# Expert stages of a four-layer network: routing rewritten, weights loaded by expert, rows kept for the combine

## The chip, the cores and the metric

One core of a Trainium2 chip runs the whole program. The metric is the time of one execution on the device in microseconds (us), the median of the runs. The profile is of one execution; its span goes from the first to the last instruction.

## The reference, cut to what matters

Input are 8 rows of 512 tokens with 256 features, 4096 tokens in all. A first layer (attention with two Fourier mixings) is followed by an expert layer, a state-space layer (Mamba) and the same expert layer again. The change touches the two expert layers alone:

```python
logits = xt @ gate_w.T + gate_b                      # xt: layernormed tokens [4096, 256], 8 experts
top_v, top_i = jax.lax.top_k(logits, TOP_K)          # TOP_K = 2
h0 = jnp.einsum('td,ehd->eth', xt, w0) + b0[:, None, :]      # H = 512
h1 = jnp.einsum('td,ehd->eth', xt, w1) + b1[:, None, :]
act = h0 * jax.nn.silu(h1)
out_all = jnp.einsum('eth,edh->etd', act, w2) + b2[:, None, :]
w = jax.nn.softmax(top_v, axis=-1)[:, :, None]
out = (w * sel).sum(axis=1)                          # sel: the rows of the two chosen experts
x = x + 0.5 * out
```

## The kernel before

The program is four stages, one behind the other, with a barrier of all engines between blocks (`end_turn`): `attention_stage`, `moe_stage` ("moe1"), `mamba_stage`, `moe_stage` again ("moe2"). An expert stage has a routing block (`moe_route`), a block that computes (`moe_experts`), and in moe2 a third block that adds the weighted expert rows to x and writes the output (`moe_combine`); behind moe1 the Mamba stage does that itself.

Tokens lie on 128 partitions in NT = 32 columns. **Routing** goes in one line. SP loads x in four groups of 8 columns (`xn`, 1 MB each), with 11 small tables behind the first. DVE does the whole layernorm of a group in `dve_layernorm`: statistics (L85), their aggregation (L88), the variance plus epsilon (L90), a wait for the power that POOL takes (L100), and the scaling of 8 tiles in place (L93). SP then stores the group as `normed_rows` (L1335) for later gathers; behind the four stores it loads all expert weights (L1337, three transfers of 4 MB and three of biases) and waits for them. PE transposes the normalized tiles in groups of four columns (L113), ACT copies them from PSUM (L1356), and PE makes the logits (L1469) with the tokens as the stationary operand and the gate weights, 8 columns wide, as the moving one: 16 products per group of four columns. DVE then ranks the experts of each token by comparing all 8 x 8 pairs (L1379 to L1385), makes gates (L1392 to L1396), and from counts that PE makes (L1474, L1475) the slot of each pair of token and expert (L1399 to L1419). Slots are sorted into 71 tiles of 128 rows, each of one expert. The table of which token stands in which slot is made in 8 chunks of 8 columns: DVE makes for each chunk a one-hot of the row in the tile (L1426, which lies in the buffer of `x_t`) and one of the tile (L1427), multiplied by the code of the token (L1429), all f32, and PE sums 8 products of them into PSUM (L1479). Two buffers of each are used in turn. DVE ends with the gate weights (L1431, L1432), the expert of each tile (L1436 to L1439) and the tables of integers (L1441 to L1448).

**Experts**: for each of the 71 tiles POOL gathers 128 rows (L1515), PE transposes them (L1597), makes `h1` and `h0` (L1602), transposes the hidden rows (L1611) and makes the output (L1619); DVE adds biases (L1580, L1584, L1572), ACT copies from PSUM and takes silu (L1546, L1561, L1552), POOL multiplies (L1532) and scatters the result into `pair_rows` (L1520). PE and DVE read the tile's expert from the table into a register (L1625, L1576), and the address of the weights is worked out from it. Row i of the loop transposes tile i+1, makes h1 of tile i, transposes the hidden rows of tile i-1, makes h0 of i and the output of i-1.

**Combine**: in 8 groups SP loads x (L1658, 0.5 MB) and the two expert rows of each token (L1659, 1 MB); DVE adds (L1675), and ACT stores (L1666).

## Time and profile before

| | |
|---|---|
| three runs | 3347.97, 3360.52, 3362.09 us |
| median | 3360.52 us |
| the profiled execution | 3352.96 us |
| its span | 3351.2 us |
| mean granted TensorE clock | 0.897 |
| busy in the span | PE 2753.6, DVE 2115.3, ACT 1243.5, POOL 1203.8 us |

Busy is the sum over an engine's instructions; instructions that overlap count once. It says how much an engine has to do, not what a stage waits for: the stages follow each other behind barriers, so each is to be read alone.

### The profile page before, as it was taken

Reading aid. Unit: us, or ns where it says so; the run is one execution under the profiler, and the core shown is the slowest. Engines: PE = TensorE matmul, PEld = TensorE weight load, DVE = VectorE, ACT = ScalarE, POOL = GpSimd, SP = SyncE. Lnnn points to the kernel's source line nnn. Section 1 sums busy time; section 2 is a strip of 40 time slices with the busy share of each in tenths; the row PEclk is TensorE's granted clock in tenths of the full one; section 3 lists DMA queues with packets and bytes.
Section 4 is the critical chain, followed back from the end, with each engine's and each line's share of the span. In section 5 each row is a group of like instructions: output and inputs, shape, how many; then the busy total and the mean of one; then the engine's idle time right before and its main releaser. Section 6 shows DMA issues by size and latency. Waiting matters only on the chain. (4 is left out here: it accounts for less than half of the span.)

```text
span 3351.2 us, 33843 instructions
## 1 busy us (share of the span) xinstructions
PE 2753.6 (82%) x10476; PEld 1425.6 (43%) x10476; DVE 2115.3 (63%) x2819; ACT 1243.5 (37%) x2088; POOL 1203.8 (36%) x691
## 2 busy tenths in 40 slices
PE   5788888898569999957788888888878657999992
PEld 3233334333555555523333343433334237555551
DVE  2777777775463323225989889899989966223234
ACT  1354444455102222225555455554555310222220
POOL 2111222211115555402543444443534620455551
PEclk7799899999559999968999999999999885999996
DMA  4433223330441111120000000000000026111115
GB/s 87 52 45 52 39 36 42 45 39 14 164 171 45 45 45 45 38 82 19 0 19 7 19 26 0 25 0 25 7 0 7 0 81 251 38 45 45 45 43 212
DMA packets 96479, 167.54 MB, mean 50 GB/s; under 512 B 14036, under 2 KB 68436, under 8 KB 94676
## 3 DMA queue, kind: packets, MB, share of 16 engines
q1 hardware_dynamic: 76408, 123.74, 14.8%
q0 software_dynamic: 13632, 37.24, 3.6%
q10 hardware_dynamic: 6272, 4.46, 0.5%
q8 instruction: 89, 1.46, 0.2%
q14 instruction: 78, 0.64, 0.1%
HBM read 100.40 MB, written 39.58 MB: 42 GB/s over the span
## 5 line engine op out<-in xcount | busy, mean ns | idle before, releaser
L862 POOL TENSOR_TENSOR mamba_drive<-mamba_dtx,mamba_b_bc 128x1280 f32<-128x1280 f32 x128 | 461.9, 3609 | 676.2 <-ACT mamba_b_bc L952 643.6
L988 DVE TENSOR_TENSOR_SCAN mamba_state<-mamba_decay,mamba_drive 128x2048 f32<-128x2048 f32 x128 | 574.9, 4492 | 70.6 <-POOL mamba_drive L862 38.5
L1602 PE MATMUL moe_h<-moe_w,moe_xs_t 128*128 x1136 | 538.1, 597 | 0.0
L1175 PE MATMUL mamba_ya<-mamba_state,mamba_ident 128*128 128x512 f32 x1024 | 487.0, 620 | 0.9 <-PEq L62 0.9
L449 DVE TENSOR_REDUCE att_negmax<-att_ring 128x1 f32<-128x512 f32 x512 | 346.6, 687 | 160.0 <-PE att_ring L577 148.4
L944 ACT ACTIVATE mamba_decay<-mamba_padded,mamba_a_neg 128x511 f32<-128x511 f32 x512 | 327.4, 712 | 144.9 <-DVE mamba_state L988 144.2
L397 ACT ACTIVATE att_probs<-att_st 128x512 f32<-128x512 f32 x512 | 288.5, 598 | 248.9 <-PE att_st L602 130.5
L1175 PEld LDWEIGHTS mamba_ya<-mamba_state,mamba_ident 128*128 128x128 f32 x1024 | 204.3, 200 | 235.9 <-issue 228.6
L1532 POOL TENSOR_TENSOR moe_hid<-moe_up,moe_sil 128x512 f32<-128x512 f32 x142 | 179.2, 1262 | 330.6 <-issue 312.1
L994 DVE TENSOR_TENSOR mamba_state<-mamba_state,mamba_cb 128x2048 f32<-128x2048 f32 x128 | 289.7, 2263 | 9.9 <-PE mamba_cb L1102 9.9
L1619 PE MATMUL moe_opx<-moe_w,moe_hid_t 128*128 x1136 | 282.2, 391 | 1.5 <-ACT moe_hid_t L1552 1.5
L1619 PEld LDWEIGHTS moe_opx<-moe_w,moe_hid_t 128*128 128x128 f32 x1136 | 204.3, 189 | 132.8 <-issue 110.8
L602 PE MATMUL att_st<-att_q,att_k 98*128 98x512 bf16 x512 | 205.5, 405 | 66.0 <-ACT att_probs L397 42.8
L1602 PEld LDWEIGHTS moe_h<-moe_w,moe_xs_t 128*128 128x128 f32 x1136 | 195.7, 192 | 139.3 <-issue 139.2
L1580 DVE TENSOR_TENSOR moe_z<-moe_h,moe_b 128x512 f32<-128x512 f32 x142 | 98.2, 692 | 232.2 <-PE moe_h L1602 232.2
L1584 DVE TENSOR_TENSOR moe_up<-moe_h,moe_b 128x512 f32<-128x512 f32 x142 | 98.2, 692 | 205.8 <-PE moe_h L1602 205.8
L577 PE MATMUL att_ring<-att_k,att_q 96*128 96x512 bf16 x512 | 206.6, 407 | 20.4 <-DMA att_k<-att_part 11.0
L1515 POOL DMA_INDIRECT moe_xs<-normed_rows,moe_token_of x142 | 148.2, 1044 | 194.8 <-SPq L1508 150.6
L1546 ACT COPY moe_xs_t<-moe_tpx 128x256 f32<-128x256 f32 x142 | 52.9, 372 | 435.0 <-PE moe_tpx L1597 435.0
L1102 PE MATMUL mamba_cb<-mamba_bc,mamba_pick 96*128 96x512 bf16 x128 | 51.2, 400 | 192.0 <-DVE mamba_state L994 157.4
L1561 ACT ACTIVATE moe_sil<-moe_z 128x512 f32<-128x512 f32 x142 | 89.3, 629 | 315.6 <-DVE moe_z L1580 315.6
L1572 DVE TENSOR_TENSOR moe_ys<-moe_opx,moe_b 128x256 f32<-128x256 f32 x142 | 60.3, 425 | 185.5 <-PE moe_opx L1619 185.5
(232 smaller groups left out, 3860.1 us busy)
## 6 DMA issues: line engine op xcount, KB each, us to landing
moe_w<-in_w SPq DMA_DIRECT2D x6, 4096.0 KB
att_q<-att_part SPq DMA_DIRECT2D x48, 256.0 KB, 8.7
att_k<-att_part SPq DMA_DIRECT2D x48, 256.0 KB, 8.1
moe_xn<-x_rows SPq DMA_DIRECT2D x8, 1024.0 KB, 8.1
normed_rows<-moe_xn SPq DMA_DIRECT2D x8, 1024.0 KB, 5.1
moe_b<-in_b SPq DMA_DIRECT2D x4, 2048.0 KB
mamba_expert_rows<-pair_rows SPq DMA_DIRECT2D x16, 512.0 KB, 4.4
moe_pair<-pair_rows SPq DMA_DIRECT2D x8, 1024.0 KB, 13.6
```

What stands on the lines that cost most here:

```text
L397: nc.scalar.activation(probs[:, u % NPR, :], st[:, u % 2, :], ACT.Exp, scale=DH ** -0.5).then_inc(t["probs_ready"], 1)
L449: nc.vector.tensor_reduce(negmax[:, g, i // TT, i % TT:i % TT + 1], bank(("scores", u)), axis=AX.X, op=ALU.max, negate=True).then_inc(t["r ...
L577: nc.tensor.matmul(bank(("scores", u)), source["q"][0:96, hh, q * P:(q + 1) * P], source["k"][0:96, hh, :], start=True, stop=True).then_in ...
L602: nc.tensor.matmul(st[:, u % 2, :], cur["k"][0:98, hh, kb * P:(kb + 1) * P], cur["q"][0:98, hh, :], start=True, stop=True).then_inc(t["st_ ...
L862: nc.gpsimd.tensor_tensor(drive[:, m % 2, :, 0:TP], source["dtx"][:, :, 0:TP], over_blocks(b_bc[:, m % 2, :], TP), ALU.mult).then_inc(t["d ...
L944: last = nc.scalar.activation(decay[:, m % 2, i, 1:], source["dt"][:, i, 1:], ACT.Exp, scale=a_neg[:, i, m % NS:m % NS + 1])
L988: nc.vector.tensor_tensor_scan(flat(state[:, n % NSLOT, :, :]), flat(decay[:, n % 2, :, :]), flat(drive[:, n % 2, :, :]), 0.0, ALU.mult, A ...
L994: nc.vector.tensor_tensor(state[:, n % NSLOT, :, :], state[:, n % NSLOT, :, :], over_blocks(cb[:, :]), ALU.mult).then_inc(t["read_ready"], 1)
L1175: last = nc.tensor.matmul(ya_banks[i], ident[:, :], state[:, n % NSLOT, i, :], start=False, stop=end_group)
L1532: nc.gpsimd.tensor_tensor(hid[:, i % 2, :], up[:, i % 2, :], sil[:, i % 2, :], ALU.mult).then_inc(t["hid_ready"], 1)
L1602: last = nc.tensor.matmul(out[:, i % 2, :], xs_t[:, i % 2, c, :], wgt[:, c, bass.ds(e * HID, HID)], start=(c == 0), stop=(c == DC - 1))
L1619: last = nc.tensor.matmul(op[:, 0:D], hid_t[:, i % 2, c, :], w2[:, c, bass.ds(e * D, D)], start=(c == 0), stop=(c == HC - 1))
```

## The change

- SP loads x into `x_rows`, which is kept through the stage; `moe_combine` adds to it and no longer loads x.
- DVE takes only the statistics. POOL makes the power and one more small product (`shift`). The scaling is split: ACT does five tiles of each group of eight, POOL three, into a buffer `normed` of two groups. ACT issues the stores of the normalized rows, and waits for the one of two groups before.
- The gate products are turned round: the gate weights, padded to 32 columns, are the stationary operand, and four groups of 512 tokens go to four strips of 32 partitions of one PSUM bank, twice. ACT copies the result, and PE transposes it back (8 transposes).
- The two best experts are found by maximum, equality and a falling rank, twice, instead of 64 comparisons; the gates come from one exponential of the difference.
- The slot tables are BF16 with the 8 columns of a chunk innermost. The code is split in two parts, by column (DVE) and by lane (ACT multiplies), so the table product is 144 columns wide; the stationary operand and the moving one are read with a step of 8 elements. The marks for the counts are BF16 too.
- Weights and biases lie by expert in `w_all` and `b_all`. `normed`, `x_t` and `l_t` live in the half of `w_all` that belongs to experts 4 to 7. SP loads experts 0 to 3 in the routing block and 4 to 7 in the experts' block, where it then waits expert by expert and raises `weights_upto`; PE waits before each tile for `weights_upto` to be above the tile's expert, a register's value.

```diff
+def load_expert(nc, sp, w, w_all, b_all, big, e):
+
+    sp.dma_start(w_all[:, e * WE:(e + 1) * WE], w["w_all"][:, e * WE:(e + 1) * WE]).then_inc(big[f"weights_loaded{e}"], 16)
+    sp.dma_start(b_all[:, e * BE:(e + 1) * BE], w["b_all"][e * BE:(e + 1) * BE].partition_broadcast(P)).then_inc(big[f"weights_loaded{e}"], 16)
...
+    n_normed, n_x_t = 2 * GT * D, QUAD * DC * S
+    normed = late[:, 0:n_normed].rearrange("p (k q d) -> p k q d", k=2, q=GT)
+    x_t = late[:, n_normed:n_normed + n_x_t].rearrange("p (s c n) -> p s c n", s=QUAD, c=DC)
+    l_t = late[:, n_normed + n_x_t:n_normed + n_x_t + 2 * S].rearrange("p (h n) -> p h n", h=2)
+    logit, mark_rank, is_first, is_second = [sb(n, [P, NT, E], F32) for n in ("logit", "mark_rank", "is_first", "is_second")]
...
+    def chunk_of(x, c, n):
+
+        return x[:, :, :].rearrange("p k q -> p (k q)")[:, c * CH:(c + 1) * CH].rearrange("p (a j) -> p a j", a=1).broadcast_to([P, n, CH])
...
+                sp.dma_start(x_rows[:, g * GT:(g + 1) * GT, :], token_major(x_d[g * GT * P:(g + 1) * GT * P, :])).then_inc(x_loaded[g], 16)
                 if g == 0:
...
-            for g in range(NT // GT):
-                sp.wait_ge(t["norm_ready"], g + 1)
-                sp.dma_start(token_major(normed_d[g * GT * P:(g + 1) * GT * P, :]), xn[:, g * GT:(g + 1) * GT, :]).then_inc(big["rows_stored"], 16)
-            for dst, src in large:
-                sp.dma_start(dst, src).then_inc(big["weights_loaded"], 16)
-            sp.wait_ge(big["weights_loaded"], 16 * len(large))
-            sp.wait_ge(big["rows_stored"], 16 * (NT // GT))
+            for e in range(E // 2):
+                load_expert(nc, sp, w, w_all, b_all, big, e)
...
+            for g in range(NGROUP):
+                k = g % 2
+                pool.wait_ge(t["var_ready"], g + 1)
+                nc.gpsimd.tensor_tensor(rstd[:, g, :], vareps[:, g, :], neghalf[:, :], ALU.pow).then_inc(t["rstd_ready"], 1)
+                pool.wait_ge(t["rstd_ready"], 2 * g + 1)
+                nc.gpsimd.tensor_tensor(shift[:, g, :], negmean[:, g, :], rstd[:, g, :], ALU.mult).then_inc(t["rstd_ready"], 1)
+                if g >= 2:
+                    pool.wait_ge(rows_stored[g - 2], 16)
+                    pool.wait_ge(t["tr_done"], 2 * DC * (g - 1))
+                for q in BY_POOL:
+                    nc.gpsimd.tensor_scalar(normed[:, k, q, :], x_rows[:, g * GT + q, :], mv[:, g, q, 0:1], rstd[:, g, q:q + 1],
+                                            ALU.subtract, ALU.mult).then_inc(t["pool_normed"], 1)
...
+            def take_transposed(j):
                 for c in range(DC):
-                    act.wait_ge(t["tr_done"], DC * g + c + 1)
-                    if g >= 2:
-                        act.wait_ge(t["logit_done"], g - 1)
-                    nc.scalar.copy(x_t[:, g % 2, c, :], tp[:, DC * (g % 2) + c, :]).then_inc(t["xt_ready"], 1)
-            act.wait_ge(t["shift_ready"], 1)
-            nc.scalar.activation(gates[:, :, :], logit[:, :, :], ACT.Exp).then_inc(t["exp_ready"], 1)
+                    act.wait_ge(t["tr_done"], DC * j + c + 1)
+                    if j >= QUAD:
+                        act.wait_ge(t["quad_done"], 1)
+                    nc.scalar.copy(x_t[:, j % QUAD, c, :], tp[:, DC * (j % 2) + c, :]).then_inc(t["xt_ready"], 1)
...
+            def store_normed(g):
+                act.wait_ge(t["act_normed"], len(BY_ACT) * (g + 1))
+                act.wait_ge(t["pool_normed"], len(BY_POOL) * (g + 1))
+                act.dma_start(token_major(normed_d[g * GT * P:(g + 1) * GT * P, :]), normed[:, g % 2, :, :]).then_inc(rows_stored[g], 16)
+
+            for g in range(NGROUP):
+                k = g % 2
+                act.wait_ge(t["rstd_ready"], 2 * g + 2)
+                if g >= 2:
+                    act.wait_ge(rows_stored[g - 2], 16)
+                    act.wait_ge(t["tr_done"], 2 * DC * (g - 1))
+                for q in BY_ACT:
+                    nc.scalar.activation(normed[:, k, q, :], x_rows[:, g * GT + q, :], ACT.Identity, scale=rstd[:, g, q:q + 1],
+                                         bias=shift[:, g, q:q + 1]).then_inc(t["act_normed"], 1)
+                if g:
+                    take_transposed(2 * g - 2)
+                store_normed(g)
+                if g:
+                    take_transposed(2 * g - 1)
+            take_transposed(2 * NGROUP - 2)
+            take_transposed(2 * NGROUP - 1)
+            for half in range(2):
+                act.wait_ge(t["quad_done"], half + 1)
+                nc.scalar.copy(l_t[:, half, :], lp[:, half, :]).then_inc(t["lt_ready"], 1)
...
+            act.wait_ge(t["r_loaded"], 16 * len(small))
+            for c in range(CHUNKS):
+                act.wait_ge(t["one_ready"], c + 1)
+                if c >= 2:
+                    act.wait_ge(t["chunk_done"], c - 1)
+                nc.scalar.activation(in_pair[:, c % 2, 1, :, :].rearrange("p n j -> p (n j)"), in_one[:, c % 2, :, :].rearrange("p n j -> p (n j)"),
+                                     ACT.Copy, scale=code_lane[:, c * CH // NT:c * CH // NT + 1]).then_inc(t["lane_ready"], 1)
+            for g in range(NGROUP):
+                act.wait_ge(rows_stored[g], 16)
...
+                for q in range(GT):
+                    last = nc.vector.bn_stats(stats[:, g, q, :], x_rows[:, g * GT + q, :])
+                link(last)
+                for q in range(GT):
+                    last = nc.vector.bn_aggr(mv[:, g, q, :], stats[:, g, q, :])
+                link(last)
+                link(nc.vector.tensor_scalar(negmean[:, g, :], mv[:, g, :, 0], -1.0, None, ALU.mult))
+                nc.vector.tensor_scalar(vareps[:, g, :], mv[:, g, :, 1], EPS, None, ALU.add).then_inc(t["var_ready"], 1)
...
+                last = nc.vector.tensor_tensor(
+                    logit[:, half * HALF:(half + 1) * HALF, :].rearrange("p (j q) e -> p j q e", q=TT),
+                    tp[:, half, :].rearrange("p (q j e) -> p j q e", q=TT, j=QUAD)[:, :, :, 0:E],
+                    gate_b[:, :].rearrange("p (a b e) -> p a b e", a=1, b=1).broadcast_to([P, QUAD, TT, E]), ALU.add)
...
-            nc.vector.tensor_tensor(ahead[:, :, :, :], others, mine, ALU.is_gt)
...
-            link(nc.vector.tensor_reduce(rank[:, :, :], ahead[:, :, :, :], axis=AX.X, op=ALU.add))
...
+            for mark, peak in ((is_first, top), (is_second, second)):
+                link(nc.vector.tensor_reduce(peak[:, :], logit[:, :, :], axis=AX.X, op=ALU.max))
+                link(nc.vector.tensor_tensor(mark_rank[:, :, :], logit[:, :, :], per_token(peak[:, :]), ALU.is_equal))
+                link(nc.vector.tensor_tensor(mark_rank[:, :, :], mark_rank[:, :, :], per_expert(fall[:, :]), ALU.mult))
+                link(nc.vector.tensor_reduce(best[:, :], mark_rank[:, :, :], axis=AX.X, op=ALU.max))
+                link(nc.vector.tensor_tensor(mark[:, :, :], mark_rank[:, :, :], per_token(best[:, :]), ALU.is_equal))
+                if mark is is_first:
+
+                    link(nc.vector.scalar_tensor_tensor(logit[:, :, :], is_first[:, :, :], -3.0e38, logit[:, :, :], ALU.mult, ALU.add))
+            nc.vector.tensor_tensor(chosen[:, :, :], is_first[:, :, :], is_second[:, :, :], ALU.add).then_inc(t["chosen_ready"], 1)
+            nc.vector.tensor_tensor(second[:, :], second[:, :], top[:, :], ALU.subtract).then_inc(t["gap_ready"], 1)
...
                 if c >= 2:
...
+                nc.vector.tensor_tensor(in_one[:, c % 2, :, :], tiles[:, :, :], chunk_of(slot_tile, c, NTILE), ALU.is_equal).then_inc(t["one_ready"], 1)
+                nc.vector.tensor_tensor(in_row[:, c % 2, :, :], lanes[:, :, :], chunk_of(slot_row, c, P), ALU.is_equal)
+                dve.wait_ge(t["one_ready"], c + 1)
+                nc.vector.tensor_tensor(in_pair[:, c % 2, 0, :, :], in_one[:, c % 2, :, :], chunk_of(code_tile, c, NTILE),
+                                        ALU.mult).then_inc(t["pair_ready"], 1)
...
+            link(nc.vector.tensor_scalar(coded[:, :], of_lane, -1.0, None, ALU.add))
+            nc.vector.tensor_scalar(spare[:, :], of_lane, 0.0, None, ALU.is_equal)
+            link(nc.vector.scalar_tensor_tensor(coded[:, :], of_tile, 2.0 * P, coded[:, :], ALU.mult, ALU.add))
...
+                g, second_part = j // 2, j % 2
+                pe.wait_ge(t["act_normed"], len(BY_ACT) * g + sum(q < TT * (second_part + 1) for q in BY_ACT))
+                pe.wait_ge(t["pool_normed"], len(BY_POOL) * g + sum(q < TT * (second_part + 1) for q in BY_POOL))
...
+            def gate_quad(half):
+                pe.wait_ge(t["xt_ready"], DC * QUAD * (half + 1))
+                for c in range(DC):
+                    for s in range(QUAD):
+                        last = nc.tensor.matmul(lp[32 * s:32 * s + 32, half, :], gate_w[:, c, :], x_t[:, s, c, :],
+                                                start=(c == 0), stop=(c == DC - 1))
+                last.then_inc(t["quad_done"], 1)
+
+            for j in range(2 * NGROUP):
+                transpose_group(j)
+                if j == QUAD:
+                    gate_quad(0)
+            gate_quad(1)
+            for half in range(2):
+                pe.wait_ge(t["lt_ready"], half + 1)
...
+                    last = nc.tensor.transpose(tp[:, half, q * P:(q + 1) * P], l_t[:, half, q * P:(q + 1) * P], ident[:, :])
+                last.then_inc(t["back_done"], 1)
...
+                pe.wait_ge(t["pair_ready"], c + 1)
+                pe.wait_ge(t["lane_ready"], c + 1)
                 for j in range(CH):
-                    last = nc.tensor.matmul(tp[:, 0, 0:NTILE], in_row[c % 2][:, j, :], in_tile[:, c % 2, j, :],
+                    last = nc.tensor.matmul(lp[:, 0, 0:2 * NTILE], in_row[:, c % 2, :, j],
+                                            in_pair[:, c % 2, :, :, j].rearrange("p k n -> p (k n)"),
                                             start=(c == 0 and j == 0), stop=(c == CHUNKS - 1 and j == CH - 1))
...
+
+        @block.sync
+        def _(sp):
+            for e in range(E // 2, E):
+                load_expert(nc, sp, w, w_all, b_all, big, e)
+            for e in range(E):
+                sp.wait_ge(big[f"weights_loaded{e}"], 32)
+                sp.sem_inc(big["weights_upto"], 1)
...
-                nc.vector.tensor_tensor(z[:, i % 2, :], h1[:, i % 2, :], b1[:, bass.ds(e * HID, HID)], ALU.add).then_inc(t["z_ready"], 1)
+                nc.vector.tensor_tensor(z[:, i % 2, :], h1[:, i % 2, :], b_all[:, bass.ds(e * BE + HID, HID)], ALU.add).then_inc(t["z_ready"], 1)
...
-            def up_product(i, e, out, wgt, done):
+            def up_product(i, e, out, at, done):
                 for c in range(DC):
-                    last = nc.tensor.matmul(out[:, i % 2, :], xs_t[:, i % 2, c, :], wgt[:, c, bass.ds(e * HID, HID)],
+                    last = nc.tensor.matmul(out[:, i % 2, :], xs_t[:, i % 2, c, :], w_all[:, bass.ds(e * WE + at + c * HID, HID)],
...
+                pe.wait_ge(big["weights_upto"], e + 1)
...
-                sp.dma_start(x[:, tiles, :], token_major(x_d[g * S:(g + 1) * S, :])).then_inc(loaded[g], 16)
...
-                dve.wait_ge(loaded[g], 32)
+                dve.wait_ge(loaded[g], 16)
```

In the order of the program PE's routing before reads (moe_tp and moe_lp are PSUM, moe_x_t is the copy of the transposed tiles, and from L1479 on it is the row one-hot):

```order
L1450 UNCONDITIONAL_BRANCH
L113 MATMUL moe_tp<-moe_ident,moe_xn 128x128 x16
L1469 MATMUL moe_lp<-moe_gate_w,moe_x_t 128x8 x8
L113 MATMUL moe_tp<-moe_ident,moe_xn 128x128 x8
...
L1474 MATMUL moe_cum<-moe_chosen,moe_before 128x256
L1475 MATMUL moe_tot<-moe_chosen,moe_ones 128x256
L1479 MATMUL moe_tp<-moe_in_tile,moe_x_t 128x72 x64
```

and now, where moe_w_all stands for normed, x_t and l_t:

```order
L1513 MATMUL moe_tp<-moe_ident,moe_w_all 128x128 x40
L1521 MATMUL moe_lp<-moe_w_all,moe_gate_w 32x512 x8
L1513 MATMUL moe_tp<-moe_ident,moe_w_all 128x128 x24
L1533 MATMUL moe_tp<-moe_ident,moe_w_all 128x128 x8
L1537 MATMUL moe_cum<-moe_chosen,moe_before 128x256
L1538 MATMUL moe_tot<-moe_chosen,moe_ones 128x256
L1543 MATMUL moe_lp<-moe_in_pair,moe_in_row 128x144 x64
```

The gate products shrink from 64 groups of two to two groups of eight, each of 512 columns, and the back transposes come behind them. ACT in the routing block, before:

```order
L1349 UNCONDITIONAL_BRANCH
L1356 COPY moe_x_t<-moe_tp 128x512 x16
L1358 ACTIVATE moe_gates<-moe_logit 128x256
L1324 UNCONDITIONAL_BRANCH
L1540 UNCONDITIONAL_BRANCH
```

and now:

```order
L1384 ACTIVATE moe_w_all<-moe_x_rows,moe_ln_shift,moe_ln_rstd 128x256 x5
L1375 DMA normed_rows<-moe_w_all 128x8x256
L1370 COPY moe_w_all<-moe_tp 128x512 x2
...
L1370 COPY moe_w_all<-moe_tp 128x512 x6
L1395 COPY moe_w_all<-moe_lp 128x512 x2
L1397 ACTIVATE moe_exp_d<-moe_second 128x32
L1403 ACTIVATE moe_in_pair<-moe_in_one,moe_code_lane 128x576 x8
```

ACT has 20 scalings, four DMA issues, two copies and eight multiplications of the table more, in the order in which they stand. POOL at the start of moe1's routing now reads:

```order
L1353 TENSOR_TENSOR moe_ln_rstd<-moe_ln_vareps,moe_ln_neghalf 128x8
L1355 TENSOR_TENSOR moe_ln_shift<-moe_ln_negmean,moe_ln_rstd 128x8
L1360 ISA
L1360 TENSOR_SCALAR moe_w_all<-moe_x_rows,moe_ln_mv,moe_ln_rstd 128x256 x3
L1353 TENSOR_TENSOR moe_ln_rstd<-moe_ln_vareps,moe_ln_neghalf 128x8
```

The ISA instruction reloads POOL's library; it stands before L334 in the kernel before too, and in moe1 alone of the two expert stages.

## Rows read from the trace of the kernel before

**Rows 1.** Busy time by window; columns: us, busy and count of each engine, granted clock, DMA share, GB/s.

```profile
868.00:978.00 110.00, 68.91 (x324) 67.66 (x324) 71.24 (x174) 9.81 (x17) 6.80 (x6) 0.52 0.64 244
1000.00:1412.00 412.00, 412.00 (x1499) 239.55 (x1498) 123.03 (x205) 101.07 (x205) 225.80 (x201) 1.00 0.14 43
2743.00:2853.00 110.00, 68.66 (x324) 67.40 (x324) 71.23 (x174) 9.79 (x17) 6.79 (x6) 0.52 0.64 243
```

**Rows 2.** Timeline, start and length in us: moe1's routing, first load and layernorm.

```profile
868.62 0.39 SPq L1329 DMA_DIRECT2D moe_xn<-x_rows  x1
...
874.72 2.71 DVE L85 BATCH_NORM_STATS2 moe_ln_stats<-moe_xn 128x6 f32<-128x256 f32 x8 [10.08 <-DMA moe_xn<-x_rows]
...
880.14 2.67 DVE L93 TENSOR_SCALAR moe_xn<-moe_xn,moe_ln_mv,moe_ln_rstd 128x256 f32<-128x256 f32 x8 [1.83 <-POOL moe_ln_rstd L100]
```

**Rows 3.** Timeline, PE in moe1's routing and, last, in the attention stage.

```profile
890.93 1.97 PE L113 MATMUL moe_tp<-moe_ident,moe_xn 128*128 128x128 f32 x8 [2.38 <-DVE moe_xn L93]
892.69 3.42 PE L1469 MATMUL moe_lp<-moe_gate_w,moe_x_t 128*128 128x8 f32 x16
...
948.55 27.59 PE L1479 MATMUL moe_tp<-moe_in_tile,moe_x_t 128*128 128x72 f32 x128 [9.66 <-DVE moe_in_tile L1429]
```

```profile
602.60 0.64 PE L613 MATMUL att_ob<-att_probs,att_v 128*32 128x256 f32 x8
```

**Rows 4.** ACT and POOL instructions near the new ones, by line: busy, mean ns, idle.

```profile
L918 ACT ACTIVATE mamba_residual<-mamba_x_in,mamba_shift_r,mamba_scale_r 128x256 f32<-128x256 f32 x32 | 16.6, 588 | 4.9 <-DVE mamba_out L1061 4.9
L1356 ACT COPY moe_x_t<-moe_tp 128x512 f32<-128x512 f32 x32 | 18.8, 586 | 128.5 <-PE moe_tp L113 128.5
L1532 POOL TENSOR_TENSOR moe_hid<-moe_up,moe_sil 128x512 f32<-128x512 f32 x142 | 179.2, 1262 | 330.6 <-issue 312.1 <-DVE moe_up L1584 18.4
```

**Rows 5.** Timeline, DVE in moe1's routing from the logits on.

```profile
924.63 0.29 DVE L1371 TENSOR_TENSOR moe_logit<-moe_lp,moe_gate_b 128x128 f32<-128x128 f32 x1 [17.32 <-PE moe_lp L1469]
...
930.16 2.29 DVE L1383 TENSOR_TENSOR moe_tie<-moe_tie,moe_lower 128x2048 bf16<-128x2048 bf16 x1
932.48 1.23 DVE L1384 TENSOR_TENSOR moe_ahead<-moe_ahead,moe_tie 128x2048 bf16<-128x2048 bf16 x1
...
936.47 0.28 DVE L1388 TENSOR_SCALAR moe_chosen<-moe_rank 128x256 f32<-128x256 f32 x1
...
938.99 0.42 DVE L1399 COPY moe_per_tile<-moe_tot 128x256 f32<-128x256 f32 x1 [0.19 <-PE moe_tot L1475]
...
945.81 1.23 DVE L1426 TENSOR_TENSOR moe_x_t<-moe_lane,moe_slot_row 128x1024 f32<-128x1024 f32 x1
946.95 0.75 DVE L1427 TENSOR_TENSOR moe_in_tile<-moe_number,moe_slot_tile 128x576 f32<-128x576 f32 x1
...
971.95 0.42 DVE L1431 TENSOR_TENSOR moe_picked<-moe_is_first,moe_gates 128x256 f32<-128x256 f32 x1
...
977.75 0.20 DVE L1448 TENSOR_SCALAR moe_token_of<-moe_token_of 128x72 int32<-128x72 int32 x1
```

**Rows 6.** What SP waited for, in total, times, longest.

```profile
SPq L1324 <- DMA moe_b<-in_b: 85.6, 2, 42.8
```

**Rows 7.** Timeline, start of moe1's experts.

```profile
982.77 0.69 PE L1597 MATMUL moe_tpx<-moe_ident,moe_xs 128*128 128x128 f32 x2 [6.64 <-DMA moe_xs<-normed_rows,moe_token_of]
```

**Rows 8.** Timeline, one tile of the experts' loop.

```profile
1081.72 0.38 PE L1597 MATMUL moe_tpx<-moe_ident,moe_xs 128*128 128x128 f32 x2
1081.93 1.88 PE L1602 MATMUL moe_h<-moe_w,moe_xs_t 128*128 x4
...
1087.76 0.38 PE L1597 MATMUL moe_tpx<-moe_ident,moe_xs 128*128 128x128 f32 x2
```

**Rows 9.** Timeline, the combine of moe2.

```profile
3299.80 0.38 SPq L1658 DMA_DIRECT2D moe_xc<-x_rows  x1
...
3306.61 3.38 DVE L1675 SCALAR_TENSOR_TENSOR moe_xc<-moe_pair,moe_weight,moe_xc 128x256 f32<-128x256 f32 x8 [14.32 <-DMA moe_pair<-pair_rows]
...
3343.58 3.38 DVE L1675 SCALAR_TENSOR_TENSOR moe_xc<-moe_pair,moe_weight,moe_xc 128x256 f32<-128x256 f32 x8 [3.12 <-DMA moe_pair<-pair_rows]
```

217 lines of the change are left out of this document (91 added, 126 removed).

## The prediction

> **What bounds the kernel now.** I read the windows first, to see which engine fills which stage. Between 1000 and 1412 us PE is busy in all 412.00 us at a granted clock of 1.00, which is the 2.4 GHz level [rows 1]: the experts' loop is bound by PE, 6.04 us from one tile to the next [rows 8], and its products stay as they are. In each of the two routing blocks PE has 69 and DVE 71 of 110 us, and the granted clock is 0.52, hardly above the 1.2 GHz level [rows 1]: there nothing is full, and a chain of single steps sets the time. The timeline then gives the milestones of that chain in moe1. The first load is issued at 868.62 [rows 2]; the second half of the logits comes at 924.63 (+0.29), after DVE stood 17.32 us for PE; `chosen` ends at 936.75; the counts are read at 938.99; the first chunk of the slot table starts at 945.81; the last table ends at 977.95 [rows 5]. That is 56.3, 11.8, 2.2, 6.8 and 32.1 us, together 109.3. moe2 has the same busy times [rows 1], so every term of routing counts twice.
>
> The waits say that the loads of weights are not the end of this chain: SP waits 42.8 us for them in each stage [rows 6]; it can begin when the fourth group is scaled and stored. The first is at 882.81, and one takes 8.1 (2.71 of statistics, 0.85 behind them, 1.83 for POOL, 2.67 of scaling [rows 2]), so that is 907 and some 5 for the store and the issues, the wait ends near 955, and DVE works until 978 [rows 5]. The combine of moe2 is another case: DVE takes 3.38 us per half group and stands 3.12 us for DMA ahead of the last, and from the first group to the last start there are seven periods in 36.97 us, 5.28 each, for 0.5 MB of x, 1 MB of pairs and 0.5 MB of output [rows 9]. It is bound by traffic.
>
> **The change, part by part** (one routing stage, in the order of the chain).
>
> *1, until the logits.* Statistics are ready 9.7 us after the first load: 874.72, 2.71 and the aggregation, up to the power at 880.14 - 1.83 = 878.31 [rows 2]. The power (under 1.83) and the small products make it 12. From there ACT has the most work per group of eight: five scalings as long as L918's, 16.6/32 = 0.52, four copies of 0.59 [rows 4] and a DMA issue of some 0.4, as SP's first [rows 2]: 5.4 us. POOL has the power and three scalings of half of L1532's width, 0.7 each from its 1262 ns [rows 4]: 4.0. DVE has 3.8. Four groups take 21.6, group 1's data come some 4 us late because its load stands behind the first load's tables, and the first gate quad stops the copies for some 3: +41. The gate quad is the term with the least evidence. It is 16 instructions of 512 f32 columns, as a f32 product is two instructions (L1479's 64 are 128 in the trace [rows 3]). Four instructions of that width take 1.88 at the high level [rows 8], so 16 one behind the other take 7.5, and 15 at the low level. But eight of 256 columns into four strips of 32 partitions took 0.64 [rows 3], where as many columns took 1.88: the strips run side by side. So I take 3.8 for a quad, and keep 15 as its upper bound. A copy (0.6), back transposes at the pace of L113's 1.97 for eight instructions [rows 3] (1.0 of them exposed) and the addition bring it to 48. The 17.3 us in which DVE waited for 3.42 us of gate products per group of four columns [rows 3] go. **Saved: 56.3 - 48 = 8.3.**
>
> *2, logits to chosen.* Ten operations that lead to each other, of 256 elements, at 0.42 and a link, and one of two inputs more: 5.5, against 11.8 with the long ones of 2048 elements (2.29 each) [rows 5]. **6.3.**
>
> *3, chosen to slots.* The gate arithmetic stood beside the counts; now only PE's two bf16 products are there, some 1.0, and the same 6.8 behind: 7.8 against 9.0. **1.2.**
>
> *4, slot table and tail.* Before, the 128 instructions of L1479 take 27.59 us, 3.45 per chunk [rows 3], more than DVE's 1.23 + 2 x 0.75 [rows 5]. Now a bf16 product is one instruction instead of two: 64 of them, 144 columns wide. L1602's f32 instructions pass 512 columns in 0.47 at the high level [rows 8], so 0.94 at the low one and 0.26 for 144: at that pace a chunk takes 2.1, the upper bound. At one column per cycle of 1.2 GHz it takes 8 x 0.12 = 1.0, which I take, as the 72 columns of L1479's instruction had 0.2155. DVE's three operations are all bf16. L1384, all bf16, took 1.23 for 2048 elements; L1383, which has one f32 operand, took 2.29 [rows 5]. At the first rate 1024 and two times 576 elements are 0.62 + 2 x 0.36 and 0.1 for the link: 1.45 a chunk; at the second, 2.6. ACT's multiplication, 0.65 from the 586 of 512 elements [rows 4], goes beside it. I take DVE's 1.45: 11.5, and a tail of 5.1, as one multiplication and two reductions leave the one before (971.95 to 977.95 [rows 5]). 16.6 against 32.1. **15.5.**
>
> Per stage 31.3, twice 62.6.
>
> Here a page speaks against the change. Both operands of the new product are read with a step of 8 bf16 elements, 16 bytes; no product in the rows above is read that way with a known price. The Trainium skill (Advanced Engine Details and Errata, Memory Cachelines) says that SBUF has cachelines of 16 bytes and that a different line for each access costs a penalty. By that rule the sum would be that of the first rival, 3299 instead of 3288.
>
> *5, the start of the experts' loop.* SP now issues 8 loads for experts 4 to 7 there, 9 MB, while POOL gathers the first rows. PE starts 982.77 - 977.95 = 4.8 us behind the routing, 6.64 of waiting for the gather [rows 7]. Eight issues of 0.4 are hidden by it. Beside the traffic I take +2 a stage, **+4**, at most +20 in all (none where the gathers' packets get through).
>
> *6, per tile.* PE gets one wait on a register's value and one step more of address arithmetic, ahead of products that keep it full [rows 8]. Its queue runs ahead of the engine, so I take 0.02 x 142 tiles, **+3**, between 0 and 14 (0.1 each).
>
> *7, combine.* 1.5 MB a group instead of 2: 5.28 x 0.75 = 3.96, above DVE's 3.46. Seven periods save 9.2, and the first arrives about 1 earlier: **-10.5**, between 8 and 13. Keeping x in SBUF costs nothing, as no engine does anything for it.
>
> *8, POOL's library* is loaded again before L1360, in moe1 alone. No row shows its price. Below it is nothing, if it runs in POOL's wait for the statistics; above I set twice the 1.83 that DVE waited for POOL's power [rows 2]. **+1.5**, 0 to 3.6.
>
> The stores move from SP's queue to ACT's; the first weights now run beside them, and group 2's scaling waits for store 0. It is issued near +15 and wanted near +26: 11 us for 1 MB, so nothing is charged. If it were late, ACT and then PE would stand.
>
> Sum: -62.6 + 4 + 3 - 10.5 + 1.5 = -64.6. The profiled execution took 3352.96, 7.6 below the median of the runs. That gives 3288.4; I predict **3288**.
>
> **The rivals.**
> A. *The strided reads double the product*: it takes 0.26 instead of 0.12, the upper bound above, PE has 2.1 a chunk, DVE waits for it, and eight chunks take 8 x 0.65 = 5.2 longer in each stage: **3299**. For it: no product of the rows is read with this step. Against: were it dearer than 2.1, PE would still have less than the 3.45 of before. (This is the page's rule as a mechanism.) Chance 0.18.
> B. *DVE's bf16 does not get L1384's rate*, because one operand is spread over the middle dimension: 2.6 a chunk, 1.2 x 8 x 2 = 19: **3307**. L1383's 2.29 speaks for it, its f32 operand against. 0.10.
> C. *The strips run one after the other, or POOL's scaling of a group takes over 5.4.* The second quad alone is 11 longer, less what quad 0 hides: +10 a stage, **3308**. 0.07.
> D. *The weights' traffic holds the gathers or the stores*: +20 in a stage or both, **3328**. 0.04.
> E. *The other side: the wait on a register in PE's loop is not hidden.* PE's instructions behind it can't be prepared until the value is compared, and weight loads that overlap now stand bare. It has to cost 65/142 = 0.46 us per tile to eat all gains; at 0.6 the time is 3288 + 82 = **3373** (the forecast has 0.02 in it). Against it: the waits there now don't show, since PE is busy in all 412 us [rows 1]. 0.04.
> That the change does only part of what it says would show as C: DVE's 2.67 per group is taken away in any case.
>
> **How the numbers follow.** Forecast 0.57, A 0.18, B 0.10, C 0.07, D 0.04, E 0.04. The likeliest case alone gives 3288. Its open costs go from about -14 (a quicker start: no 4 us of late data, quads hidden; combine at 13) to +15 (gathers, tiles). Down I go to 3264, where also steps 2 and 4 come 5 us shorter a stage. Up, B and C must be in: 3318. The bound of a difference, 0.5%, is 17 us: faster is under 3343.7. All but E are: 0.94 faster, 0.02 the same (D and B together), 0.04 slower.
>
> **What would show it.** In the profile of after: the routing stages last 76 to 80 us instead of 109; logits near +48; `chosen` 5.5 behind; eight chunks at 1.45 with DVE hardly idle; L1543 at 0.12 each (0.24 is A); L1521's 16 in 3.8 (15 is C); the tile period still 6.04 (6.5 and more is E); combine groups 3.9 to 4.0 apart. Wrong would be a routing above 95, or any period of tiles above 6.15, which outweighs the whole combine.

## The result and the profile after

The changed kernel takes 3318.74 us, the median of four runs (3313.29 to 3321.67), against 3359.77 of the kernel before, run beside it: a ratio of 0.9886, with an interval of 0.987 to 0.9903. It is faster, by 41 us where 72 were forecast (3360 - 3288), and the time lies 0.7 above the upper end of the range. The profiled execution has a span of 3317.5 against 3351.2. The two spans differ by 33.7 us, where the sum said 64.6.

The prediction took its sum off the profiled execution of before, 3352.96, which lies 7 us below the median of the runs. Off the median, 3359.77, the same sum gives 3295, and its range would have ended near 3325. So which side of the range's end the time falls on hangs on the base. That the sum promised too much does not: it is too large by 24 us by the medians and by 31 by the spans. What follows goes by the spans.

The windows of the kernel after show the same two kinds of stage as [rows 1] (columns: us; busy and count of PE, PEld, DVE, ACT, POOL; granted clock; DMA share; GB/s):

```profile
870.00:964.00 94.00, 36.12 (x170) 21.56 (x170) 42.50 (x145) 25.84 (x47) 22.14 (x23) 0.58 0.52 193
886.00:913.00 27.00, 5.73 (x27) 4.68 (x25) 10.98 (x54) 4.59 (x9) 7.63 (x8) 0.56 1.04 411
1000.00:1400.00 400.00, 400.00 (x1456) 232.67 (x1455) 119.40 (x199) 97.39 (x198) 219.92 (x197) 1.00 0.14 44
```

The experts' loop is as full as before. In routing PE has 36 us of work instead of 69 and DVE 43 instead of 71, but the block is only 16 of its 109 us shorter. The second line is the reason to be looked for: for 27 us in the middle of routing no compute engine has more than 11 us of work, and the DMA engines are full.

The timeline of moe1's routing after (start, length; in brackets the idle time before, and what ended it) has the milestones of [rows 2], [rows 3] and [rows 5]. DVE:

```profile
876.73 2.71 DVE L1414 BATCH_NORM_STATS2 moe_ln_stats<-moe_x_rows 128x6 f32<-128x256 f32 x8 [10.01 <-DMA moe_x_rows<-x_rows]
886.00 2.71 DVE L1414 BATCH_NORM_STATS2 moe_ln_stats<-moe_x_rows 128x6 f32<-128x256 f32 x8 [5.47 <-DMA moe_x_rows<-x_rows]
...
929.81 0.29 DVE L1425 TENSOR_TENSOR moe_logit<-moe_tp,moe_gate_b 128x128 f32<-128x128 f32 x1 [0.41 <-PE moe_tp L1533]
...
935.17 0.42 DVE L1440 TENSOR_TENSOR moe_chosen<-moe_is_first,moe_is_second 128x256 bf16<-128x256 f32 x1
...
949.03 0.46 DVE L1470 TENSOR_TENSOR moe_in_one<-moe_tiles,moe_slot_tile 128x576 bf16<-128x576 bf16 x1 [0.67 <-PE moe_lp L1543]
949.40 0.68 DVE L1471 TENSOR_TENSOR moe_in_row<-moe_lanes,moe_slot_row 128x1024 bf16<-128x1024 bf16 x1
950.01 0.45 DVE L1473 TENSOR_TENSOR moe_in_pair<-moe_in_one,moe_code_tile 128x576 bf16<-128x576 bf16 x1
951.11 0.46 DVE L1470 TENSOR_TENSOR moe_in_one<-moe_tiles,moe_slot_tile 128x576 bf16<-128x576 bf16 x1 [0.65 <-PE moe_lp L1543]
...
963.58 0.20 DVE L1498 TENSOR_SCALAR moe_token_of<-moe_token_of 128x72 int32<-128x72 int32 x1
```

ACT and POOL in the same stretch:

```profile
886.41 0.40 ACTq L1375 DMA_DIRECT2D normed_rows<-moe_w_all  x1
891.85 2.56 ACT L1384 ACTIVATE moe_w_all<-moe_x_rows,moe_ln_shift,moe_ln_rstd 128x256 f32<-128x256 f32 x5 [6.64 <-POOL moe_ln_shift L1355]
...
913.50 2.56 ACT L1384 ACTIVATE moe_w_all<-moe_x_rows,moe_ln_shift,moe_ln_rstd 128x256 f32<-128x256 f32 x5 [16.50 <-issue]
```

```profile
897.14 0.21 POOL L1355 TENSOR_TENSOR moe_ln_shift<-moe_ln_negmean,moe_ln_rstd 128x8 f32<-128x8 f32 x1
913.52 3.63 POOL L1360 TENSOR_SCALAR moe_w_all<-moe_x_rows,moe_ln_mv,moe_ln_rstd 128x256 f32<-128x256 f32 x3 [16.17 <-DMA normed_rows<-moe_w_all]
```

SP's first load of weights:

```profile
883.27 2.85 SPq L1252 DMA_DIRECT2D moe_w_all<-in_w_all  x1
```

PE:

```profile
919.03 3.26 PE L1521 MATMUL moe_lp<-moe_w_all,moe_gate_w 128*32 128x512 f32 x16
...
926.49 1.92 PE L1521 MATMUL moe_lp<-moe_w_all,moe_gate_w 128*32 128x512 f32 x16 [0.80 <-ACT moe_w_all L1370]
...
944.59 16.93 PE L1543 MATMUL moe_lp<-moe_in_pair,moe_in_row 128*128 128x144 bf16 x64 [8.34 <-DVE moe_in_pair L1473]
972.83 0.69 PE L1669 MATMUL moe_tpx<-moe_ident,moe_xs 128*128 128x128 f32 x2 [11.31 <-DMA moe_xs<-normed_rows,moe_token_of]
```

What a reader is to see: at 897.35 POOL has the power and shift of group 2 and nothing to do for 16.17 us. Its buffer is that of group 0, whose store was issued at 886.41, three microseconds behind the first weights, and lands 27.1 us later. ACT's line names no releaser ("issue"), but its program waits for the same store there; POOL's line names it. Then DVE stands some 0.65 us for PE in each chunk of the slot table from the fourth on (1.06 in the third). And PE's first transposition of gathered rows comes 9.05 us behind the routing (963.78), where it was 4.8 [rows 7].

The ledger, in us; spans of a stage are the difference of the starts and ends above (the start of routing is its first load, 870.71 after), and those of moe2 in the same way:

| | before | forecast | after |
|---|---|---|---|
| first load to logits, moe1 | 56.3 | 48 | 59.4 |
| logits to chosen | 11.8 | 5.5 | 5.5 |
| chosen to slots | 9.0 | 7.8 | 7.5 |
| slot table and tail | 32.1 | 16.6 | 20.7 |
| routing, moe1 / moe2 | 109.3 / 108.8 | 78 / 78 | 93.1 / 92.6 |
| routing to PE's first gathered rows, moe1 | 4.8 | 6.8 | 9.05 |
| a tile of the experts' loop | 6.04 | 6.06 | 6.05 |
| a group of the combine | 5.28 | 3.96 | 3.42 |

The combine after, its eight groups:

```profile
3285.88 23.36 DVE L1748 SCALAR_TENSOR_TENSOR moe_x_rows<-moe_pair,moe_weight,moe_x_rows 128x256 f32<-128x256 f32 x56 [13.13 <-DMA moe_pair<-pair_rows]
3309.79 3.38 DVE L1748 SCALAR_TENSOR_TENSOR moe_x_rows<-moe_pair,moe_weight,moe_x_rows 128x256 f32<-128x256 f32 x8 [0.56 <-DMA moe_pair<-pair_rows]
```

Seven groups run without a gap: (3309.79 - 3285.88)/7 = 3.42 each, hardly more than DVE's own 3.38. In [rows 9] the last stood 3.12 us for its data, and the period was 5.28.

### The profile page after: what moved, and what is told of

Its sections match the earlier page's. It is cut to its first block and busy times, and to the rows that moved or that the text cites. A ratio compares the mean times of both kernels' runs of the same rounds, so it can differ in the third digit from the quotient of the medians.

```text
span 3317.5 us, 33475 instructions
## 1 busy us (share of the span) xinstructions
PE 2682.7 (81%) x10168; PEld 1332.2 (40%) x10168; DVE 2057.7 (62%) x2761; ACT 1275.5 (38%) x2148; POOL 1228.3 (37%) x725
## 5 line engine op out<-in xcount | busy, mean ns | idle before, releaser
L1674 PE MATMUL moe_h<-moe_w_all,moe_xs_t 128*128 x1136 | 538.1, 597 | 0.0
L1691 PE MATMUL moe_opx<-moe_w_all,moe_hid_t 128*128 x1136 | 282.2, 391 | 1.5 <-ACT moe_hid_t L1624 1.5
L1691 PEld LDWEIGHTS moe_opx<-moe_w_all,moe_hid_t 128*128 128x128 f32 x1136 | 204.3, 189 | 134.1 <-issue 112.1
L1674 PEld LDWEIGHTS moe_h<-moe_w_all,moe_xs_t 128*128 128x128 f32 x1136 | 195.7, 192 | 139.2 <-issue 139.1
L1652 DVE TENSOR_TENSOR moe_z<-moe_h,moe_b_all 128x512 f32<-128x512 f32 x142 | 98.0, 690 | 243.9 <-PE moe_h L1674 243.9
L1656 DVE TENSOR_TENSOR moe_up<-moe_h,moe_b_all 128x512 f32<-128x512 f32 x142 | 98.1, 691 | 208.2 <-PE moe_h L1674 208.2
L1644 DVE TENSOR_TENSOR moe_ys<-moe_opx,moe_b_all 128x256 f32<-128x256 f32 x142 | 60.2, 424 | 183.5 <-PE moe_opx L1691 183.5
## 6 DMA issues: line engine op xcount, KB each, us to landing
moe_w_all<-in_w_all SPq DMA_DIRECT2D x16, 1536.0 KB, 18.6
moe_b_all<-in_b_all SPq DMA_DIRECT2D x16, 640.0 KB, 20.7
normed_rows<-moe_w_all ACTq DMA_DIRECT2D x8, 1024.0 KB, 14.2
```

Source lines behind the costliest of these rows:

```text
L1674: last = nc.tensor.matmul(out[:, i % 2, :], xs_t[:, i % 2, c, :], w_all[:, bass.ds(e * WE + at + c * HID, HID)], start=(c == 0), stop=(c = ...
L1691: last = nc.tensor.matmul(op[:, 0:D], hid_t[:, i % 2, c, :], w_all[:, bass.ds(e * WE + 2 * DC * HID + c * D, D)], start=(c == 0), stop=(c ...
```

## The experiments

Each ran beside the kernel before on the same chip; ratios are to that, and the change alone is at 0.9886 (0.987 to 0.9903). Where no other kernel is named, the edit is on the changed kernel. Times of stages come from each run's own profile, moe1 / moe2.

**1. hold_weights: the first weights behind the stores.**

```diff
+            for g in range(NGROUP):
+                sp.wait_ge(rows_stored[g], 16)
             for e in range(E // 2):
                 load_expert(nc, sp, w, w_all, b_all, big, e)
```

> Edit: SP waits for all four stores of normalized rows before it issues the weights of experts 0 to 3. Theory T (traffic): store 0 is late because the weights' packets share the DMA engines with it, and its landing holds POOL and ACT in group 2 for 16.2 and 15.8 us. Then stores land in about 5 us as before the change, the wait before POOL's third L1360 group falls from 16 us to under 3, routing goes from 93 to 78 to 81 us in each stage, and the kernel takes 3318.7 - 2 x 13 = about 3292. Rival Q (queue): stores issued from ACT are late by themselves, or by what they read; then nothing changes, 3319. Rival W: the weights, now issued some 30 us later, are late for the first tile; then the wait moves to the start of the experts.

3284.4 us, ratio 0.9782 (0.975 to 0.9813). Routing takes 77.0 / 76.7. The landing of ACT's stores (the answer for its line; us from issue, in both stages), first of the kernel after:

```profile
DMA to landing us min/median/max: 4.4/14.2/27.0
```

and of hold_weights:

```profile
DMA to landing us min/median/max: 4.4/4.5/8.4
```

POOL's third group now follows its second directly (shift ready at 901.64):

```profile
901.63 3.62 POOL L1362 TENSOR_SCALAR moe_w_all<-moe_x_rows,moe_ln_mv,moe_ln_rstd 128x256 f32<-128x256 f32 x3
```

The stall goes when the weights go behind the stores, so theory T holds and Q is out: the stores are issued by the same engine as before and read the same buffers. W is out too: the time from routing to the first h1 product is 12.3 us, as in the kernel after (12.75).

**2. half_before: half of those weights in their old place.**

```diff
-            for e in range(E // 2):
+            for e in range(E // 4):
+                load_expert(nc, sp, w, w_all, b_all, big, e)
+            for g in range(NGROUP):
+                sp.wait_ge(rows_stored[g], 16)
+            for e in range(E // 4, E // 2):
                 load_expert(nc, sp, w, w_all, b_all, big, e)
```

> Edit, on the kernel after: SP issues experts 0 and 1 (4.4 MB) where all four stood (8.9 MB), and 2 and 3 behind the four stores. It sizes theory T. With 8.9 MB issued 3 us ahead of it, store 0 landed after 27 us, and with none after 4.5. If the store lands only when the bytes issued ahead of and beside it are through, at some 410 GB/s, half the bytes give about 4.5 + 11 = 16 us: it lands near +31, 4.5 us after it is wanted, against 16.2; routing takes 93.0 - 11.5 = about 81.5, kernel 3296. If it is the number of transfers that stand in the queues and not their bytes, or if store 1 is held in its turn, routing stays above 85. If the store lands in under 10 us, half the traffic is free of charge, and routing takes 77.

3302.29 us, ratio 0.9847 (0.983 to 0.9865); routing 84.4 / 83.8, between the two others.

```profile
904.59 3.63 POOL L1364 TENSOR_SCALAR moe_w_all<-moe_x_rows,moe_ln_mv,moe_ln_rstd 128x256 f32<-128x256 f32 x3 [7.73 <-DMA normed_rows<-moe_w_all]
```

```profile
DMA to landing us min/median/max: 4.4/8.7/18.7
```

With 0, 4.4 and 8.9 MB ahead, POOL stands 0, 7.7 and 16.2 us for the store. The wait grows in proportion to the weights ahead. The edit halves their bytes and the number of their transfers alike, so it does not tell the one from the other; that the number alone counts was to leave routing above 85, and it is at 84.4, too near to rule that out. My figures for the wait were 3 us too low: the store took up to 18.7 instead of 16.

**3. four_buffers: no one waits for a store.**

```diff
-    n_normed, n_x_t = 2 * GT * D, QUAD * DC * S
+    n_normed, n_x_t = NGROUP * GT * D, QUAD * DC * S
-    l_t = late[:, n_normed + n_x_t:n_normed + n_x_t + 2 * S].rearrange("p (h n) -> p h n", h=2)
+    l_t = b_all[:, (E // 2) * BE:(E // 2) * BE + 2 * S].rearrange("p (h n) -> p h n", h=2)
-                if g >= 2:
-                    act.wait_ge(rows_stored[g - 2], 16)
-                    act.wait_ge(t["tr_done"], 2 * DC * (g - 1))
```

and the same three lines in POOL; `g % 2` becomes `g` where `normed` is used.

> Edit: the normalized rows of all four groups have a buffer of their own, so nothing waits for a store; the weights still run beside the stores. T and Q both expect the stall in group 2 to go. T expects stores that still land late (14 us in the median, up to 27), without anyone waiting; the steps of ACT (5.4 us a group) and POOL (5.5) then set the pace: group 2 starts right behind group 1, logits near +44 instead of +59, routing 78 us, kernel about 3290. If the time stays above 3310, the stall was not the store but the order of ACT's instructions.

3306.51 us, ratio 0.9855 (0.9823 to 0.9888); routing 87.0 / 86.8, logits at +53. Only 6 of 16 us came back, a miss. ACT's timeline has the rest:

```profile
898.27 1.04 ACT L1367 COPY moe_w_all<-moe_tp 128x512 f32<-128x512 f32 x2
899.45 10.75 ACTq L1372 DMA_DIRECT2D normed_rows<-moe_w_all  x1
910.25 1.07 ACT L1367 COPY moe_w_all<-moe_tp 128x512 f32<-128x512 f32 x2 [10.94 <-issue]
```

The issue of the third store, 0.37 us otherwise, holds ACT for 10.75, and the copies that PE waits for stand behind it. It ends at 910.20. The first two stores are not through then: they land 28.0 and 23.4 us after their issue, at 913.5 and 917.3. So the issue did not wait for a store to land, and what set it free no run shows; with the weights behind the stores (hold_weights) the third issue takes 0.37. The wait changed its form, from a semaphore to an issue. The stores now land after 21.5 us in the median. So more buffers did not cure it here; fewer bytes in the way did.

**4. row_jmajor: the stationary operand in a row.**

```diff
-    in_row = sb("in_row", [P, 2, P, CH], BF16)
+    in_row = sb("in_row", [P, 2, CH, P], BF16)
-                nc.vector.tensor_tensor(in_row[:, c % 2, :, :], lanes
+                nc.vector.tensor_tensor(in_row[:, c % 2, :, :].rearrange("p j n -> p n j"), lanes
-                    last = nc.tensor.matmul(lp[:, 0, 0:2 * NTILE], in_row[:, c % 2, :, j],
+                    last = nc.tensor.matmul(lp[:, 0, 0:2 * NTILE], in_row[:, c % 2, j, :],
```

> Edit: the one-hot of the row (in_row, the moving operand's partner that is loaded as weights) is laid out with the 8 columns of a chunk outermost, so PE reads 128 elements in a row; DVE writes it with a step of 128 elements instead. The product now takes 0.2645 us (16.93/64). Theory S (the step of 16 bytes costs): if it is this operand, the product falls towards 0.13, 8 x 8 x 0.13 = 8 us less of PE per stage, of which DVE's 1.6 a chunk leaves about 4, kernel -8. Theory L (load and product one behind the other at the low clock, (128 + 144)/1200 = 0.227, whatever the step): no change of the 0.2645 beyond 0.04. Either way DVE's L1471 may lose its rate by writing with a step: 0.68 to at most 1.2 us each.

3375.02 us, ratio 1.0059 (1.0041 to 1.0077), slower than before the change. One chunk of PE, and DVE's line in moe1 (busy, mean ns):

```profile
962.22 2.21 PE L1543 MATMUL moe_lp<-moe_in_pair,moe_in_row 128*128 128x144 bf16 x8 [3.06 <-DVE moe_in_pair L1473]
```

```profile
L1471 DVE TENSOR_TENSOR moe_in_row<-moe_lanes,moe_slot_row 128x1024 bf16<-128x1024 bf16 x8 | 37.6, 4697 | 0.0
```

PE's eight products still take (2.21 - 0.43)/7 = 0.254 each: this operand does not carry the price. Writing with a step of 256 bytes costs DVE 4.70 us instead of 0.68. I had set at most 1.2. Eight chunks of it outweigh all the rest: routing takes 119.9 / 118.5, some 26 us a stage more than in the changed kernel.

**5. pair_jmajor: the moving operand in a row.** `in_pair` becomes `[P, 2, CH, 2, NTILE]`, PE reads `in_pair[:, c % 2, j, :, :]`, DVE and ACT write it through the view "p j n -> p n j".

> Edit: the same for the other operand, in_pair (moving, 144 columns): the 8 columns of a chunk outermost, PE reads 144 elements in a row, DVE and ACT write with a step. Theory S expects this operand to carry most of the price, as 144 columns pass through at each product: 0.2645 falls to 0.13 to 0.16. Theory L: no change beyond 0.04. DVE's L1473 may go from 0.45 to 0.75, ACT's L1403 stays at 0.78.

3343.77 us, ratio 0.9968 (0.9947 to 0.9988).

```profile
959.31 1.18 PE L1543 MATMUL moe_lp<-moe_in_pair,moe_in_row 128*128 128x144 bf16 x8 [2.29 <-DVE moe_in_pair L1473]
```

```profile
L1403 ACT ACTIVATE moe_in_pair<-moe_in_one,moe_code_lane 128x576 bf16<-128x576 bf16 x8 | 22.4, 2798 | 11.9 <-DVE moe_in_one L1470 11.9
L1473 DVE TENSOR_TENSOR moe_in_pair<-moe_in_one,moe_code_tile 128x576 bf16<-128x576 bf16 x8 | 21.3, 2666 | 0.0
```

The product is at (1.18 - 0.327)/7 = 0.122 (0.327 is the last product's own time). The granted clock is 0.50, the 1.2 GHz level, through the slot tables of this run, of row_jmajor and of the changed kernel (944 to 962 us there), so the clock does not make the difference. The stationary operand is still read with its step here, so that one costs nothing that shows at this pace. Theory S holds for the moving operand and L is out. But the writers pay more than PE saves, ACT as well, which I had left at 0.78.

**6. pair_column: in a row, and written in a row.** `in_one` and `in_pair` have the columns outermost, and DVE compares in that order:

```diff
+                nc.vector.tensor_tensor(in_one[:, c % 2, :, :], numbers_b, column_of(slot_tile, c), ALU.is_equal).then_inc(t["one_ready"], 1)
+                nc.vector.tensor_tensor(in_pair[:, c % 2, :, 0, :], in_one[:, c % 2, :, :], column_of(code_tile, c),
```

> Edit, on the kernel after: in_one and in_pair with the 8 columns of a chunk outermost, and DVE compares in this order too, the slot's number spread over the innermost 72 elements; nothing is written with a step, and PE's moving operand is read in a row. PE's product goes to 0.12 as with the step writes of pair_jmajor (0.122), so a chunk's 8 to 1.0. Theory R1 (DVE keeps the fast bf16 rate): L1470 and L1473 stay 0.45, a chunk takes DVE's 1.5 instead of 2.09, 8 x 0.6 x 2 = 9 us less, kernel about 3310. Theory R2 (an operand spread over the innermost dimension loses the rate): 0.75 each, DVE 2.0 a chunk, kernel 3317 to 3319.

3318.51 us, ratio 0.9885 (0.9864 to 0.9906): no difference from the change, as R2 said. PE and DVE:

```profile
955.38 1.18 PE L1550 MATMUL moe_lp<-moe_in_pair,moe_in_row 128*128 128x144 bf16 x8 [0.76 <-DVE moe_in_pair L1480]
```

```profile
955.24 0.75 DVE L1477 TENSOR_TENSOR moe_in_one<-moe_number_b,moe_slot_tile 128x576 bf16<-128x576 bf16 x1
955.91 0.69 DVE L1478 TENSOR_TENSOR moe_in_row<-moe_lanes,moe_slot_row 128x1024 bf16<-128x1024 bf16 x1
956.51 0.75 DVE L1480 TENSOR_TENSOR moe_in_pair<-moe_in_one,moe_code_tile 128x576 bf16<-128x576 bf16 x1
```

Now PE waits for DVE. An operand spread over the innermost dimension takes 0.75, one spread over the middle dimension 0.45. The step of the changed kernel buys DVE's rate and pays for it on PE; both ways a chunk takes about 2 us.

**7. late_half: experts 4 to 7 behind the first product.**

```diff
+                if e == E // 2:
+                    sp.wait_ge(t["h1_done"], 1)
+                    for late_e in range(E // 2, E):
+                        load_expert(nc, sp, w, w_all, b_all, big, late_e)
```

> Edit, on the kernel after: in the experts' block SP issues the weights of experts 4 to 7 only when the first h1 product is done, not at the start. From the end of routing to the first h1 product took 7.3 us before the change and 12.75 now. Theory T (the loads' 9 MB share the DMA engines with the first gathers): back to 7.3 to 8.5, kernel 4.5 x 2 = 9 us less, about 3310. Rival B (the block's start itself is slower: more semaphores and registers to set up, and POOL's first gather begins 1.98 instead of 1.64 behind routing): under 1 us changes. Rival W: experts 4 to 7, now 13 us later, are late for their first tile near the 35th: not seen, as that is 200 us away.

3311.12 us, ratio 0.9857 (0.9833 to 0.9881); the intervals overlap, so the stage decides. From the end of routing (971.54) to the first h1 product:

```profile
976.75 0.69 PE L1671 MATMUL moe_tpx<-moe_ident,moe_xs 128*128 128x128 f32 x2 [7.47 <-DMA moe_xs<-normed_rows,moe_token_of]
979.12 0.69 PE L1671 MATMUL moe_tpx<-moe_ident,moe_xs 128*128 128x128 f32 x2 [1.67 <-DMA moe_xs<-normed_rows,moe_token_of]
979.60 6.27 PE L1676 MATMUL moe_h<-moe_w_all,moe_xs_t 128*128 x8
```

8.06 / 7.66 us, where the changed kernel has 12.75 / 12.14: 4.6 per stage back. T holds, and B and W are out.

**8. x_first, on hold_weights: x ahead of the tables.** SP's loop over `small` moves from behind the first load of x to behind the fourth.

> Edit, on hold_weights: SP issues all four loads of x ahead of the 13 small tables. In hold_weights group 1's statistics stood 5.2 us for its x, and POOL 3.3 us for them. Theory: POOL's groups then follow each other at 5.5 us, logits 3.3 us earlier in each stage, kernel 6 us below hold_weights, ratio to before about 0.9764. Rival: ident is now the last to be wanted first, PE's transposes wait for all 13 tables until some +17 and delay the chain: then nothing or slower.

3279.54 us, ratio 0.9761 (0.9735 to 0.9788); routing 73.3 / 72.5, so 3.6 / 4.1 less than in hold_weights. That is as expected, but the rival is half there: PE's first transposition starts at 894.10, 18.8 behind the first load, where hold_weights had it at 14.0. It then makes 32 at once and catches up.

**9. reload_x: the combine loads x again.**

```diff
+                sp.dma_start(x[:, tiles, :], token_major(x_d[g * S:(g + 1) * S, :])).then_inc(loaded[g], 16)
```

> Edit, on the kernel after: the combine loads x again into x_rows (0.5 MB a group) as before the change. Theory: the combine was bound by traffic and is now bound by DVE (3.41 us a group against 5.28); with the load it is at 5.0 to 5.3 again and the last stage from the last expert row to the end is 14 us longer, kernel about 3332. Rival: the gain came from elsewhere in that stage (fewer issues, where pair_rows lie), then it stays within 3 us.

3334.32 us, ratio 0.9941 (0.9914 to 0.9967). First and last group:

```profile
3284.91 3.38 DVE L1749 SCALAR_TENSOR_TENSOR moe_x_rows<-moe_pair,moe_weight,moe_x_rows 128x256 f32<-128x256 f32 x8 [14.26 <-DMA moe_pair<-pair_rows]
...
3320.80 3.38 DVE L1749 SCALAR_TENSOR_TENSOR moe_x_rows<-moe_pair,moe_weight,moe_x_rows 128x256 f32<-128x256 f32 x8 [2.03 <-DMA moe_pair<-pair_rows]
```

(3320.80 - 3284.91)/7 = 5.13 a group. From the last expert row to the end of the span it is 57.8 us (3270.65 to 3328.5), against 44.7 (3272.75 to 3317.5) without the load. So the load of x is worth 13.1 of the 14.2 us that the combine gained.

**10. three: hold_weights, x_first and late_half together.**

> Edit: hold_weights, x_first and late_half together. Each alone took from the stage what its wait was: 16.2 us, about 3.3 and 4.7 per stage. Theory: the three waits lie one behind the other on the same chain, so they add up: 3318.7 - 2 x 24.2 = 3270, ratio to before 0.974. Rival: late_half's part was already gained by hold_weights, whose weights reach the experts' block at another time; then the ratio stays at x_first's 0.976.

3270.72 us, ratio 0.9764 (0.9742 to 0.9786). By the profile the parts add up: routing 73.5 / 72.7, start of the experts 7.7 / 7.2, so 24.6 / 24.9 less than in the changed kernel, as the theory said. The ratio is no lower than x_first's, as the rival said; but the executions of one kernel spread by some 10 us, the two ratios were taken at different times, and their intervals are 0.002 wide to each side. A stage that an edit leaves alone repeats within a microsecond or so (routing takes 93.1, 93.7 and 93.6 us in moe1 of the changed kernel, late_half and reload_x, and 92.6, 93.0 and 92.1 in moe2), and I take the stage times as the answer.

**11. all_four: three and pair_column.**

> Edit: three plus pair_column. Alone, pair_column took PE's product from 0.26 to 0.12 and DVE's two operations from 0.45 to 0.75, a chunk from 2.09 to 1.94. Expected: 1.2 us a stage, 2.4 in all, which the interval will hardly tell from nothing; ratio 0.973.

3269.66 us, ratio 0.9749 (0.9727 to 0.9771); routing 73.0 / 72.5. Not to be told from three.

**12. share_dve: all_four, and DVE scales two tiles of eight.**

```diff
-    BY_ACT, BY_POOL = (0, 1, 2, 4, 5), (3, 6, 7)
+    BY_ACT, BY_POOL, BY_DVE = (0, 1, 2, 4), (3, 7), (5, 6)
```

DVE scales its two tiles of a group behind the statistics of the next one, and PE and ACT's store wait for them.

> Edit: all_four, and the scaling of a group of eight tiles is shared by four (ACT), two (POOL) and two (DVE, behind the statistics of the next group). POOL has 1.66 + 0.20 + 3.63 = 5.5 us a group for three tiles, 1.21 each, where I had estimated 0.7; it sets the pace of 5.5 from group to group. Theory (POOL is the bound): the pace falls to about 4.5 (POOL 4.3, DVE 4.5, ACT 4.7), 3 x 1.0 = 3 us a stage less, 6 in all, ratio about 0.971. Rival: ACT's order of copies and stores is the bound, then under 1 us a stage.

3254.28 us, ratio 0.971 (0.969 to 0.9729), the fastest. Routing takes 70.1 / 71.8. POOL in moe2:

```profile
2726.63 1.68 POOL L1359 TENSOR_TENSOR moe_ln_rstd<-moe_ln_vareps,moe_ln_neghalf 128x8 f32<-128x8 f32 x1
2728.39 0.20 POOL L1361 TENSOR_TENSOR moe_ln_shift<-moe_ln_negmean,moe_ln_rstd 128x8 f32<-128x8 f32 x1
2732.39 2.59 POOL L1366 TENSOR_SCALAR moe_w_all<-moe_x_rows,moe_ln_mv,moe_ln_rstd 128x256 f32<-128x256 f32 x2 [3.79 <-PE moe_tp L1537]
```

and PE there:

```profile
2728.52 5.70 PE L1537 MATMUL moe_tp<-moe_ident,moe_w_all 128*128 128x128 f32 x32 [24.89 <-DMA moe_behind<-in_behind]
```

POOL was the bound: its groups come at 4.4 us at first. In moe1 2.8 of the theory's 3 us are there. In both stages PE starts late, because it waits for all 13 tables and x_first put them last (the rival of x_first): 18.6 us behind the first load in moe1, 20.0 in moe2. POOL's third group stands 1.40 us for it in moe1 and 3.79 in moe2, where only 0.6 came back. The medians of all_four and share_dve are 15 us apart; these stages give 3.9 of them (2.8, 0.6, and 0.5 at the starts of the experts), and the profiled executions are 5.4 apart in their spans. The profiled one of share_dve was its slowest, 12 us above its median. Where the rest lies is not shown, and the executions of one kernel spread by as much.

## Why the prediction was wrong

The direction was right; the size was not, and most of the miss hangs on one sentence. In order of size, for both stages:

**The step that failed: the stores "wanted near +26: 11 us for 1 MB, so nothing is charged".** Store 0 was issued at +15.7 and wanted at +26.6, both as I had them. It landed at +42.8. The sentence held its 11 us against 1 MB alone, though the one before it says that the first weights now run beside it. 8.9 MB were issued 3 us earlier, and at the 411 GB/s of the window that is 22 us. In the kernel before, the weights stood behind the stores on one queue, SP's, and this order protected them; the change moved the stores to ACT's queue and so past them. hold_weights shows 16.1 / 15.9 us a stage, half_before the proportion, four_buffers the same wait in another form. That is 32 us of a gap of 30.9. The Trainium skill says it plainly (Trainium Kernel Development and Optimization, Key Constraints): DMAs of the SP, ACT and POOL queues run on the same 16 engines and interleave. The runs agree that they share: at most 27.0 us to a landing against 8.4. They show as well that the small store got no quick turn: it landed only when about all the bytes issued ahead of it were through; why, they do not show. Rival D named this traffic and gave it 0.04. Its 3328 is +20 in each of the two stages; the runs show 16 in each.

**Term 5, the start of the experts' loop: +4 forecast.** late_half gives 4.7 / 4.5 back, 9 in all. The mechanism is the one named, mis-sized by 5 and within the bound of 20.

**Term 4, the slot table: 11.5 for eight chunks.** They take 2.09 each, 16.7, and the tail, part of which now runs beside PE's last products, gives 1.1 of it back. Rival A was right and had 0.18: with the step in the moving operand a product takes 0.26, without it 0.122. DVE's three operations were right (1.5 busy a chunk). By the rule of the Trainium skill (Advanced Engine Details and Errata, Memory Cachelines) a different line of 16 bytes for each access costs a penalty; the trace agrees for the moving operand, with a factor of 2.1, while without its step the stationary one changes the product by 0.01. No run tries another step than 16 bytes, so the line as the cause rests on the rule alone. Over both stages 8.2 us with the tail.

**Term 1, until the logits: 48.** Without the stall it is 43.3 / 43.0 (hold_weights), 4.7 and 5.0 better than forecast (the sum at the end takes 4.7 for each). There the four groups are scaled at +35.8 in moe1 where I had +41: the first quad stops no scaling, for which I had charged 3, and the last group takes POOL's 3.6 and not a whole step. Besides, 41 and my parts behind it, 3.8, 0.6, 1.0 and 0.3, are 46.7 and not 48. The quads took 3.26 and 1.92 us, the second while the granted clock was 1.00 (the 2.4 GHz level, second line below), where four instructions of that width took 1.88 [rows 8], so the four strips do run side by side, and the upper bound of 15 is out. POOL's scaling was too cheap: 1.21 a tile, not 0.7, so POOL and not ACT sets the pace, at 5.5 against 5.4. That is the second condition of rival C, but the pace rose by 0.1 a group, where C had 10 a stage. That this term was too dear was luck, and it hid 9.4 us of the other errors. The windows of the two quads in the changed kernel, with the granted clock in the third place from the end:

```profile
919.00:922.00 3.00, 3.00 (x17) 0.59 (x16) 0.00 (x0) 2.56 (x5) 3.00 (x4) 0.54 0.76 252
926.00:928.50 2.50, 2.01 (x17) 0.57 (x18) 0.00 (x0) 0.95 (x3) 0.00 (x0) 1.00 0.30 100
```

**Terms 2 and 3** came out at 5.5 and 7.5, against 5.5 and 7.8.

**Term 7, the combine: -10.5, 8 to 13.** It gave 14.2 in the spans (58.9 to 44.7), and 13.1 by reload_x. I had scaled the period with the bytes to 3.96; it went to DVE's 3.42, so the traffic left is no bound.

**Term 6, the wait on a register, and rival E: +3.** PE is busy 400.00 of 400 us, and a tile takes 6.05, as these two lines three tiles apart show, against 6.04 [rows 8]:

```profile
2851.04 0.38 PE L1669 MATMUL moe_tpx<-moe_ident,moe_xs 128*128 128x128 f32 x2
...
2869.19 0.38 PE L1669 MATMUL moe_tpx<-moe_ident,moe_xs 128*128 128x128 f32 x2
```

From PE's first h1 product to its last output the two loops are 1.3 us longer in all. E is out.

**Term 8, POOL's library:** POOL's scaling starts 0.08 us behind the shift in moe1, and as close in moe2; 0 instead of 1.5.

Together: 32.1 (stores) + 8.2 (slot table) + 6.4 (PE's first h1 product is 5.5 and 4.9 later behind routing than before, less the 4 charged) - 9.4 (logits) - 0.6 (chosen to slots) - 3.7 (combine) - 1.7 (loops) - 1.5 (library) = 29.8 of the 30.9. The other 1.1 lie in the attention and Mamba stages, which the change doesn't touch.

The range failed with the same sentence: its end of 3318 held B (3307) or C (3308), each alone, but neither the two together, which are 3327, nor D at 3328. And D had its low chance because the sentence on the stores charged nothing.

## What to carry to other kernels

When a change moves a transfer to another queue, ask what its old queue had kept behind it, and hold the slack against all bytes under way, not its own. More buffers did not help here while the bytes were in the way: the wait moved into the issue. What helped was to issue what has time (weights for later tiles, tables) behind what is waited for: the three such orders gave back 16, 4.6 and 3.9 us a stage, about what each wait had cost. And an operand's layout is paid for by all who touch it: weigh PE's price for a step against what the writers pay for writing in a row.

## What was not expected of the hardware

- A DMA issue on ACT's queue took 10.75 us instead of 0.37, with two stores of 1 MB unfinished and 8.9 MB of weights under way; everything in ACT's program stood behind it. SP's issue of its first weights, behind its loads of x, took 2.85 us where the next of its kind took 0.43.
- Writing bf16 with a step of 256 bytes: DVE 4.70 us for 1024 elements instead of 0.68. With 288 bytes: DVE 2.67 and ACT 2.80 for 576, instead of 0.45 and 0.78. That is 4.6 to 4.9 ns an element on either engine.
- A moving bf16 operand of 144 columns read with a step of 16 bytes: 0.26 us a product against 0.122. The stationary one: 0.26 against 0.254. All at the 1.2 GHz level (granted clock 0.50).
- DVE keeps the fast bf16 rate with an operand spread over the middle dimension (0.45 for 576), and loses it with one spread over the innermost (0.75).
- POOL scales 256 elements by two values per partition in 1.21 us, the time of a product of two tensors of 512 [rows 4].
